# Router scores spread to all partitions through memory instead of through TensorE

### Which function is being tuned?

```python
x = x + attn(layernorm(x))      # 16 heads of 16; w = sigmoid(q k^T * scale); w / (sum(w) + eps)
def ffn(x):                     # on layernorm(x); B 8, L 512, D 256
    k = int(L * 0.75)
    scores = einsum('bld,d->bl', x, w_router)
    _, top_idx = top_k(scores, k)
    selected = take_along_axis(x, top_idx[:, :, None], axis=1)
    processed = gelu(einsum('bkd,de->bke', selected, w_block))
    return x.at[batch_idx, top_idx].set(processed)
x = x + ffn(layernorm(x))
```

### What was edited?

For all batches but the last, the job "sc" and its copy are gone. Once the scores of a batch are there, SyncE writes them to a row in memory (128 partitions x 16 bytes), in front of the next batch's first spill, and after that spill reads them back into every partition (512 floats x 128 partitions). In memory token t * 128 + p stands at p * 4 + t, so the counts read s_row with a stride of four elements; count_higher waits for the read. Each PSUM bank keeps the jobs that it had, without "sc".

```diff
--- before.py
+++ after.py
@@ -93,6 +93,11 @@
 
 def jobs_of(step):
 
+    return [job for job in all_jobs(step) if job[1] != "sc"]
+
+
+def all_jobs(step):
+
     if not isinstance(step, int):
         return JOBS
     early = [job for job in JOBS if job[1] == "qk" and job[4] == 0]
@@ -138,6 +143,7 @@
 
 def layer(nc, x, wq_t, wk_t, wv_t, wo_t, w_router, w_block, out):
     parts = nc.dram_tensor("qk_parts", (4 * PARTS + 2, P, S), F32, kind="Internal").ap()
+    score_d = nc.dram_tensor("score_rows", (S,), F32, kind="Internal").ap()
     x_d = x.rearrange("b (s p) h -> b p s h", p=P)
     out_d = out.rearrange("b (s p) h -> b p s h", p=P)
 
@@ -213,6 +219,8 @@
         x_first = sem("x_first")
         x_loaded = sem("x_loaded")
         turned = sem("turned")
+        score_out = sem("score_out")
+        row_in = sem("row_in")
         spilled = [sem(f"spilled{i}") for i in range(2)]
         stacked = [sem(f"stacked{g}") for g in range(GROUPS)]
         slots_done = sem("slots_done")
@@ -312,7 +320,7 @@
                 if job[3] == jobs[n][3]:
                     return job, 0
 
-            before = JOBS if not isinstance(step, int) else [] if step == -1 else jobs_of(step - 1)
+            before = jobs_of(step) if not isinstance(step, int) else [] if step == -1 else jobs_of(step - 1)
             for job in reversed(before):
                 if job[3] == jobs[n][3]:
                     return job, -1
@@ -386,6 +394,19 @@
                                          src[0:run * D, :, first_head:first_head + 2, :]
                                          .rearrange("r i h n -> r i (h n)")).then_inc(stacked[g], 16)
                             slot += run
+
+            def scores_to_memory(value):
+
+                sp.wait_ge(scored, value["routed"])
+                sp.dma_start(score_d.rearrange("(p t) -> p t", t=TC), score[:, :]).then_inc(score_out, 16)
+
+            def scores_from_memory(value):
+
+                if value["ranked"] is not None:
+                    sp.wait_ge(rank_done, value["ranked"])
+                sp.wait_ge(score_out, value["score_out"])
+                sp.dma_start(s_row[:, :], score_d.rearrange("(a n) -> a n", a=1).broadcast_to([P, S])
+                             ).then_inc(row_in, 16)
 
             def values(b, on):
 
@@ -409,6 +430,10 @@
                     value["based"] = nth(b - 1, 2, 1)
                 if on[-1]:
                     value["out", 0], value["out", 1] = nth(b - 1, 2, 0), nth(b - 1, 2, 1)
+                if on[-1] and on[0]:
+                    value["routed"] = nth(b - 1, 1)
+                    value["score_out"] = nth(b - 1, 16, 15)
+                    value["ranked"] = None if isinstance(b, int) and b == 1 else nth(b - 2, 4, 0)
                 if not isinstance(b, int):
                     value = {k: sp.to_reg(v) if v is not None else None for k, v in value.items()}
                 return value
@@ -423,8 +448,13 @@
                 if on[2] and not first_batch:
                     sp.wait_ge(ln1_done, value["normed"])
                     load_x(b + 2)
+                if "routed" in value:
+                    scores_to_memory(value)
                 if on[1] and not first_batch:
                     spill(value, 0)
+                if "routed" in value:
+                    scores_from_memory(value)
+                if on[1] and not first_batch:
                     spill(value, 1)
                     stack(value, 0)
                 if first_batch:
@@ -515,11 +545,6 @@
                     if i == 0:
                         pe.wait_ge(ln2_done, nth(m, 1))
                     mm = transposes(bank, xn2, i)
-                elif kind == "sc":
-                    pe.wait_ge(scored, nth(m, 1))
-                    for t in range(TC):
-                        mm = nc.tensor.transpose(ps[:, t * P:(t + 1) * P],
-                                                 score[:, t:t + 1].broadcast_to([P, P]), ident[:, :])
                 elif kind == "h":
                     if i == 0:
                         pe.wait_ge(taken["xt"], nth(m, 2, 1))
@@ -739,10 +764,6 @@
                 act.wait_ge(ready[kind], nth(b, PER[kind], i))
                 nc.scalar.copy(dst[:, 0, i, :], ps_m[BANK[kind, i]][:, :]).then_inc(hi[kind], 1)
 
-            def take_scores(b):
-                act.wait_ge(ready["sc"], nth(b, 1))
-                nc.scalar.copy(s_row[:, :], ps_m[BANK["sc", 0]][:, :]).then_inc(taken["sc"], 1)
-
             def first_part(b, i):
 
                 act.wait_ge(ready["qk"], nth(b, 4, i))
@@ -838,8 +859,6 @@
                         hi_part(kind, b + off, i, xn_t)
                     elif kind == "xt":
                         hi_part(kind, b + off, i, xn2_t)
-                    elif kind == "sc":
-                        take_scores(b + off)
                     elif kind == "h":
                         square(b + off, i)
 
@@ -1041,15 +1060,18 @@
 
             def count_higher(b, i):
 
-                dve.wait_ge(taken["sc"], nth(b, 1))
+                dve.wait_ge(row_in, nth(b, 16, 15))
+                by_chunk = s_row[:, :].rearrange("q (p t) -> q t p", t=TC)
                 for t in (2 * i, 2 * i + 1):
                     own = score[:, t:t + 1]
                     if t > 0:
-                        nc.vector.tensor_scalar(higher[:, t, 0:t * P], s_row[:, 0:t * P], own, None, ALU.is_ge,
+                        nc.vector.tensor_scalar(higher[:, t, 0:t * P].rearrange("q (t p) -> q t p", p=P),
+                                                by_chunk[:, 0:t, :], own, None, ALU.is_ge,
                                                 ALU.add, accum_out=count[:, t, 0:1])
-                    nc.vector.tensor_scalar(higher[:, t, t * P:S], s_row[:, t * P:S], own, None, ALU.is_gt, ALU.add,
+                    nc.vector.tensor_scalar(higher[:, t, t * P:S].rearrange("q (t p) -> q t p", p=P),
+                                            by_chunk[:, t:TC, :], own, None, ALU.is_gt, ALU.add,
                                             accum_out=count[:, t, 1:2])
-                    op = nc.vector.scalar_tensor_tensor(higher[:, t, S:S + P], s_row[:, t * P:(t + 1) * P], own,
+                    op = nc.vector.scalar_tensor_tensor(higher[:, t, S:S + P], by_chunk[:, t, :], own,
                                                         before[:, :], ALU.is_equal, ALU.mult,
                                                         accum_out=count[:, t, 2:3])
                 if i == 1:
```

### Where does the old version spend its time?

How to read it: one execution, slowest core, us unless ns; L and a number is a source line. 1 busy time by engine, 2 the same in 40 slices (tenths; PEclk the granted TensorE clock), 3 DMA queues, 4 the chain that set the end, 5 groups by cost and what they waited for, 6 DMA issues and landing times.

```text
span 387.2 us, 8028 instructions
## 1 busy us (share of the span) xinstructions
PE 369.7 (95%) x2766; PEld 214.5 (55%) x2766; DVE 280.0 (72%) x876; ACT 314.6 (81%) x389; POOL 91.2 (24%) x87
## 2 busy tenths in 40 slices
PE   5999999999999999999999999999999999998963
PEld 5864444546555465546555465545555466666563
DVE  4973435588768796588768796588767794587986
ACT  4377988889988998889988998889988996888812
POOL 4010011111721063111721063111721062110235
PEclk9999999999999999999999999999999999999988
DMA  6477577693949484784929486784939286800002
GB/s 203 163 183 145 137 163 164 139 186 101 184 155 172 136 163 130 196 183 113 212 109 176 134 150 135 199 180 114 207 115 158 106 163 226 160 7 2 3 27 81
DMA packets 30520, 54.98 MB, mean 142 GB/s; under 512 B 3168, under 2 KB 16352, under 8 KB 30496
## 3 DMA queue, kind: packets, MB, share of 16 engines
q1 hardware_dynamic: 30496, 54.67, 61.3%
HBM read 33.69 MB, written 20.97 MB: 141 GB/s over the span
## 4 chain that ended last, share of the span: by engine, by line
PE 86%; DVE 4%; ACT 4%; issue 2%; POOL 2%; DVEq 0%; POOLq 0%; ACTq 0%
PE ps_m L476 30%; PE ps_o L567 25%; PE ps_s L544 18%; ACT pr L765 4%; PE ps_m L461 3%; PE ps_o L616 3%; PE ps_s L594 2%; PE ps_s L476 1%; PE ps_m L521 1%; DVE stats L882 1%; PE ps_m L628 1%; PE ps_o L470 1%; DVE higher L1179 0%; POOL v_x L1364 0%; PE ps_m L639 0%
## 5 line engine op out<-in xcount | busy, mean ns | idle before, releaser
L765 ACT ACTIVATE pr<-ps_s 128x1024 f32<-128x1024 f32 x256 | 249.0, 1030 | 35.0 <-PE ps_s L544 30.3
L567 PE MATMUL ps_o<-pr,v_x 128*32 128x512 f32 x896 | 107.7, 598 | 0.3 <-DVE v_in L1024 0.2
L544 PE MATMUL ps_s<-qk_st 48*128 48x512 f32 x448 | 84.4, 451 | 0.9 <-ACT pr L765 0.8
L544 PEld LDWEIGHTS ps_s<-qk_st 48*128 48x128 f32 x448 | 36.3, 184 | 63.1 <-ACT pr L765 48.9
L567 PEld LDWEIGHTS ps_o<-pr,v_x 128*32 128x32 f32 x896 | 23.4, 109 | 50.6 <-issue 49.6
L1379 POOL TENSOR_TENSOR att_t<-att,att_t 128x512 fp32r<-128x512 f32 x14 | 18.1, 1292 | 130.5 <-ACT att_t L758 130.5
L1374 POOL TENSOR_TENSOR rstd<-ve,minus_half 128x4 f32<-128x4 f32 x15 | 15.8, 1050 | 126.7 <-DVE ve L899 126.7
L998 DVE STREAM_TRANSPOSE o_x<-ps_o 128x512 f32<-128x512 f32 x28 | 20.1, 717 | 20.1 <-PE ps_o L567 19.9
L956 DVE TENSOR_TENSOR split<-ps_m,split 128x512 fp32r<-128x512 f32 x32 | 22.0, 688 | 16.5 <-ACT split L751 16.4
L476 PE MATMUL ps_m<-wv,xn_t 128*128 128x256 f32 x192 | 26.9, 289 | 0.0
L476 PEld LDWEIGHTS ps_m<-wv,xn_t 128*128 128x128 f32 x192 | 23.6, 188 | 5.7 <-issue 5.7
(11 more groups left out here) (123 smaller groups left out, 497.7 us busy)
## 6 DMA issues: line engine op xcount, KB each, us to landing
qk_st<-qk_parts SPq DMA_DIRECT2D x62, 256.0 KB, 5.9
qk_parts<-split SPq DMA_DIRECT2D x28, 512.0 KB, 2.8
qk_st<-qk_parts SPq DMA_DIRECT2D x62, 128.0 KB, 6.6
out<-y_out SPq DMA_DIRECT2D x16, 256.0 KB, 3.6
x_in<-in_L_attn_x SPq DMA_DIRECT2D x7, 512.0 KB, 9.5
x<-in_L_attn_x SPq DMA_DIRECT2D x7, 512.0 KB, 4.7
qk_parts<-split SPq DMA_DIRECT2D x8, 256.0 KB, 3.2
x_in<-in_L_attn_x SPq DMA_DIRECT2D x2, 256.0 KB, 2.9
```

The source lines that it names most:

```text
L544: mm = nc.tensor.matmul(ps_s[:, n % 2, tile * S:(tile + 1) * S], k_st[rows, pair, kc * P:(kc + 1) * P], q_st[rows, pair, :], start=True, s ...
L567: mm = nc.tensor.matmul(ps_o[j * VW:(j + 1) * VW, :], v_x[:, kc, GROUP * g + j, :], pr[:, p, kk, j, :], start=kc == 0, stop=kc == TC - 1)
L765: nc.scalar.activation(pr[:, r % 2, kk, 2 * pair:2 * pair + 2, :].rearrange("p j q -> p (j q)"), ps_s[:, n % 2, :], ACT.Sigmoid, scale=SCA ...
```

### What were the times without the change?

| what | value |
|---|---|
| time, median of 3 | 389.74 us |
| profiled execution: its own time, its span | 389.2 us, 387.2 us |
| busy: TensorE, ScalarE, VectorE, GpSimd | 369.7, 314.6, 280.0, 91.2 us |
| granted TensorE clock over the span | 0.994 |
| 126.0 to 170.5 us (one batch): TensorE, ScalarE, VectorE | 44.50, 39.37, 34.44 us |
| share of the chain that ended last: TensorE | 86% |
| mean share of the DMA engines in that batch | 0.69 |
| time in which TensorE itself waited for the copy of s_row, 85 to 355 us | 1.3 us, once, at 350.06 us |

### Faster or slower?

| | before | after |
|---|---|---|
| time, median | 389.65 us (4 runs, 389.32 to 390.17) | 395.58 us (4 runs, 395.38 to 396.04) |
| profiled span | 387.2 us | 393.6 us |
| busy: TensorE, ScalarE, VectorE | 369.7, 314.6, 280.0 us | 370.3, 311.2, 293.8 us |
| chain that ended last: TensorE, VectorE, ScalarE | 86%, 4%, 4% | 60%, 22%, 9% |

A forecast was written before the change was run, and what follows sets the result against it. The prediction took TensorE to bound the steady batches. A gain of 3.2 to 4.1 us over the batches, plus 0.3 us in the last step that might be lost, led to 386.2 us, between 384.8 and 389.0 us.

The forecast's parts named there:

- I expect the same rate for the strided read.: VectorE's rank counts, reading the row four elements apart, were expected to keep the contiguous 1.0 ns an element.
- The gain: Per steady batch, four score-spreading transposes off TensorE and a copy off ScalarE: 0.46 to 0.59 us, 3.2 to 4.1 us.
- The row's arrival: Write and read through memory, about 5.6 us, end near 133 us, before the first count at perhaps 133.8 us.
- the credit of the last step: In the last step a 1.3 us TensorE wait on the copy goes; 0.3 us credited, which may be given back.
- The slower case that was named: Strided read at twice the cost, row 1 us late, seven batches: 394.7 us; chance of slower by over 0.2%: 0.12.
- The path that was named: Slow counts and a late row make the transpose of the sums 3.3 us late; TensorE waits about 1.3 us a batch.

### Why was the prediction wrong?

Forecast was 386.2 us, 0.9% faster; measured was 395.58 us, 1.5% slower. The main cause is the strided read. The scores come back from memory interleaved, so that VectorE's rank counts read a row of 512 floats four elements (16 bytes) apart, and 512 elements then took 1.20 us instead of 0.74 us. With that one access made contiguous again, everything else of the change kept, the kernel took 386.67 us; with that access put alone into the kernel before, it took 397.03 us against 389.55 us.

**The step that failed: "I expect the same rate for the strided read."** It took 1.0 ns an element from contiguous counts and applied it to an access that no row showed. Measured was 1.9 ns an element at 16 bytes apart, and about the contiguous rate at 8 bytes apart (longest count 764 ns against 737 ns, in one run). The SBUF Cachelines section of the page "Advanced Engine Details and Errata" of the Trainium skill says that SBUF has 16-byte lines and that full speed needs at least two hits on one. By that rule the read four floats apart has one hit a line and is slow, the one two floats apart has two and isn't; both runs agree. The page "SBUF — State Buffer" of the Trainium skill, in a note under Door 1: The DMA port swizzle, puts the stride that is free at 4 fp32; this case's runs put four on the slow side, and the measurement decides.

**The gain was right.** Taking the four transposes (0.59 us) and the copy off was put at 0.46 to 0.59 us a batch. With the contiguous read a batch took 42.99 us instead of 43.48 us: 0.49 us.

**The row's arrival was about right in the middle; the credit of the last step was lost.** It was put at about 133 us, against a need at 133.8 us, with a microsecond of delay harmless. In the changed kernel's batch at 134 us no wait for it shows. With contiguous counts three earlier batches waited for it. A microsecond of delay was not quite harmless: the batch with a wait of 1.22 us took 0.40 us more than the others. The last step was credited with 0.3 us that it might give back. There the row came 1.4 us late, and with contiguous counts that step and the tail took 0.33 us more than before: the credit was given back, and as much again.

**The slower case that was named had the cause and nearly the time, but not the path.** It said: the strided read at twice the cost, 2.6 us a batch, and TensorE waiting 1.3 us in each batch for VectorE's transpose of the sums, 394.7 us. The counts of a middle batch ended only 1.5 us later. Ten of the eleven counts grew by 2.0 us together, where twice the cost (1.0 ns more for each of their 2,432 elements) would give 2.4 us. The eleventh took 1.04 us instead of 1.45 us, which hid 0.4 us: in both kernels it ended less than 0.2 us after a multiplication on GpSimd that ran beside it, and why it is stretched was not tested. The row was not late either. So the transpose came 1.15 us late instead of 3.3 us, still in time for TensorE in the middle batches. What hit was ScalarE's queue, which the prediction left out. The gate's sigmoid waited 1.03 us for VectorE, and the attention sigmoids that feed TensorE stood behind it. With the gate queued one sigmoid later the changed kernel took 392.91 us and got back 0.54 us of the 1.04 us that the stride costs in a batch; the rest also arose between the same two groups of TensorE's score matmuls, where the only recorded waits are for ScalarE. The path that was named did come true in the last step, where the room is small: TensorE waited 3.12 us for the transpose. The late row alone made it wait 1.25 us there, the slow counts alone 1.50 us. The prediction had nothing for what came behind the long wait: at a granted clock of 0.58 the next 32 matmuls took 3.26 us instead of 1.93 us, while after the waits of 1.25 and 1.50 us the clock stayed at 1.00 and they took 1.93 us.

The sum by the traces, against the kernel before. Up to the last step: 0.49 us a batch saved and 1.04 us a batch lost to the stride make 3.3 us more over six batches, less 0.2 us by which the changed kernel was ahead at 80 us: 3.1 us. From the last step on: 3.3 us more, 2.2 us of it the later start behind the late transpose, 1.3 us the slower clock, and 0.2 us back. Together 6.4 us of span, beside 5.9 us between the medians. With a chance of 0.12 for slower, the doubt about the stride was weighed far too low for something that one access pattern in the diff decides.

### What carries over to other kernels?

Once a diff changes the distance between the elements that an instruction reads, its old duration is no evidence: 512 floats took 0.74 us at 4 bytes apart, about as much at 8 bytes, and 1.20 us at 16 bytes. When data comes back from memory, its order there decides what every reader pays; the reads are repeated (eleven counts a batch here), the write happens once. No run here wrote the scores in the order in which the counts want them, so what such a write would cost stays open.

An engine that is only 72% busy can still set the time through another engine's queue. Ask of each result that comes later who waits for it in order, and what stands behind the one that waits.

### What did the runs show of the hardware?

- VectorE's compare-and-sum on fp32 in SBUF: 1.0 ns an element contiguous, no slower two elements apart (one run), 1.9 ns an element four elements apart, whether ScalarE or a DMA had written the row.
- After TensorE had run nothing for 3.1 us, its granted clock was 0.58 over the next 3.26 us, with 0.50 in the middle of them; after waits of 1.25 and 1.50 us at the same place it stayed at 1.00.
- A write of 2 KB from 128 partitions, 16 bytes each, let the read behind it start 1.5 us after the write's own issue in a middle batch (127.65 to 129.12 us) and 2.4 us after it in the last step (350.00 to 352.44 us). The read of 2 KB into each of 128 partitions landed after 4.7 us in the median; the prediction had 2.8 us, from a spill of twice the size.
